# Softmax division moved ahead of the transposes, and the product with the values turned around

## The chip, the core and the metric

The kernel runs on one core of a Trainium2 chip. The metric is the device time of one execution in microseconds (us). Three timed runs of the kernel before gave 3299.60, 3299.02 and 3291.29 us, median 3299.02.

## The reference, cut to what matters

The program is a small hybrid model over `x` of 16 sequences x 256 tokens x 256 channels, in float32. Four residual layers follow each other: causal attention, a routed spline layer, a gated delta-rule attention with 16 heads of 128, and the routed spline layer again. The change is in the first layer only:

```
h    = layernorm(x)                                # 16 x 256 x 256
qkv  = h @ w_qkv.T + b_qkv                         # 16 heads of 16
q, k = rope(q), rope(k)
att  = einsum('bhtd,bhsd->bhts', q, k) / sqrt(16)  # masked above the diagonal
prob = softmax(att, axis=-1)                       # exp(att - max) / its row sum
out  = einsum('bhts,bhsd->bhtd', prob, v)
x    = x + out.reshape(B, T, C) @ w_out.T + b_out
```

## The kernel before, in words

Every engine runs a program of its own, in the order in which it was written, and counting semaphores tie the programs together (`A[...]` for the attention stage). The attention stage takes the 16 sequences one after the other; `sequences` peels the first and the last and loops over the 14 between. What one engine does in one sequence is its function `body(b, more)`, and inside that function the order of the calls is the schedule.

A sequence has 256 queries, two tiles of 128 (`j` = 0 and 1). The 16 heads times two tiles are cut into 12 **units** (`unit(u)`). Units 0 to 3 hold four heads of tile 0, whose 128 queries see 128 keys: 4 x 128 columns. Units 4 to 11 hold two heads of tile 1, whose queries see 256 keys: 2 x 256 columns. A unit is always 128 x 512 numbers, one PSUM bank. It passes through these steps:

- `scores(u)` on TensorE (L1800 to L1819), for two units at once: a bfloat16 product that puts the mask into the banks (L1811), then the products of queries and keys (L1816), each in half of the array's rows. The two units lie side by side in `SCORE_BANKS`.
- `minima(u)` on VectorE (L1338): the row minimum of the negated scores.
- `exps(u)` on ScalarE (L908): one exponential for each head, four or two instructions, into `prob[:, u % 4]`.
- `weigh(u)` on TensorE (L1826): four transposes of `prob` into bank 6 or 7.
- `turned(u)` on ScalarE (L916): the copy into `probT`.
- `apply(u)` on TensorE (L1841): the products with the values. The turned probabilities are the standing operand (128 x 128), and 17 columns stream through: the 16 values of the head and a column of ones, which gives the row sum. A float32 product is two records in the trace.

When a tile's heads are all there, `weighted_values(j)` on VectorE takes the reciprocal of the row sums (L1344) and multiplies (L1345) into `att`. At the start of the next sequence `att_turned` transposes `att` (TensorE L1786, the copy on ScalarE L899), `project_att` multiplies by `w_out` (L1793, L1795), and `residual_a` on VectorE adds the result to the stream (L1320).

In the same bodies run two other strands. The next sequence is prepared: `normalised`, `tokens`, `queries_keys`, `values_in`, `rope`, `rotated` and `turned_in`. And the routing of the sequence before is worked out: `examined(0)` to `examined(5)` on VectorE, `signs` on ScalarE, and on GpSimd three calls for each sequence, `scales` (L689 to L695, five small instructions), `add_normed` (L700) and `routed_part` (L704). GpSimd does nothing else in this stage.

## Time and profile before

| | |
|---|---|
| timed runs, median (lowest to highest) | 3299.02 us (3291.29 to 3299.60) |
| profiled execution, its own time | 3290.8 us |
| its span in the trace | 3288.9 us |
| mean granted TensorE clock over the span | 0.951 |
| attention stage (start of the span to the last residual) | about 659 us |
| one sequence at full clock | 37.80 us |
| TensorE, VectorE, ScalarE, GpSimd busy in it | 37.10, 22.96, 22.15, 4.35 us |

A matmul's record includes its way through the array, so TensorE's busy time says little of how near it is to its peak. What it does say here is that the records follow each other with no gap. The numbers before an engine's name in a timeline are the start and the length in us. "idle before" is the time in which the engine had nothing to run, and the arrow names the instruction whose end ended it. A granted clock of 1.00 is the upper of the two levels, 2.4 GHz, and 0.50 is 1.2 GHz.

### The profile page before, as it was taken

How to read it: one execution, taken by the hardware profiler on the slowest of the kernel's cores; microseconds unless marked ns; L12 is line 12 of the kernel's file. 1: busy time of each engine (PE TensorE's matmuls, PEld its weight loads, DVE VectorE, ACT ScalarE, POOL GpSimd, SP SyncE). 2: the span in 40 equal slices, each digit the busy share in tenths (PEclk: the TensorE clock that was granted, in tenths of full speed). 3: DMA queues.
4: the chain of work that ended last, by engine and by line, in shares of the span. 5: the costliest groups of instructions: out<-in, count | busy, mean ns of one | idle time of the engine just before them, and what ended most of it. 6: DMA issues, size and time to landing. Idle time of an engine off the chain costs nothing.

```text
span 3288.9 us, 60848 instructions
## 1 busy us (share of the span) xinstructions
PE 2928.9 (89%) x19888; PEld 2424.0 (74%) x19888; DVE 2503.2 (76%) x6373; ACT 2093.2 (64%) x4556; POOL 1808.7 (55%) x1913
## 2 busy tenths in 40 slices
PE   4999999945669999999999999999999999987863
PEld 3777777734558888888888888888888888865652
DVE  4556665574668788788888888888888888889986
ACT  2555655523447777777777777777777777754531
POOL 1111111132677667676676767768676686766442
PEclk9999999957889999999999999999999999989985
DMA  2000000002575656746656566566666566543311
GB/s 94 1 0 0 0 0 0 1 26 74 162 201 165 194 181 176 208 142 200 199 165 197 159 195 194 163 195 177 181 188 184 174 176 196 162 131 91 102 34 51
DMA packets 572119, 422.72 MB, mean 129 GB/s; under 512 B 228691, under 2 KB 475219, under 8 KB 571734
## 3 DMA queue, kind: packets, MB, share of 16 engines
q1 hardware_dynamic: 571862, 419.51, 44.0%
q8 instruction: 135, 2.21, 0.3%
q14 instruction: 122, 1.00, 0.1%
HBM read 276.39 MB, written 143.01 MB: 128 GB/s over the span
## 4 chain that ended last, share of the span: by engine, by line
PE 73%; DVE 12%; POOL 7%; ACT 3%; issue 3%; DMA 1%; SPq 0%; DVEq 0%; POOLq 0%; ACTq 0%
PE bank L1987 25%; PE bank L2038 15%; PE bank L2135 6%; PE bank L1841 5%; POOL oT L805 4%; PE bank L2043 3%; PE bank L1753 3%; PE bank L1816 3%; PE bank L1826 3%; PE bank L2018 2%; PE bank L2026 1%; ACT oT L1092 1%; DVE acc L1534 1%; PE bank L1795 1%; PE bank L1811 1%
## 5 line engine op out<-in xcount | busy, mean ns | idle before, releaser
L772 POOL TENSOR_TENSOR acc<-acc,shifted 128x510 f32<-128x510 f32 x384 | 585.6, 1527 | 553.7 <-DVE acc L1534 550.5
L1534 DVE SCALAR_TENSOR_TENSOR acc<-bank,conv_w,acc 128x254 f32<-128x254 f32 (+1 forms) x1536 | 628.6, 471 | 98.5 <-ACT acc L1022 95.1
L1987 PE MATMUL bank<-x_k,w_kq 128*128 128x256 f32 x2048 | 503.6, 391 | 13.0 <-DMA x_k<-xT_scratch 8.9
L1020 ACT ACTIVATE shifted<-bank,conv_w 128x255 f32<-128x255 f32 x768 | 367.0, 478 | 217.9 <-issue 147.3
L1022 ACT ACTIVATE acc<-bank,conv_b,conv_w 128x256 f32<-128x256 f32 x768 | 439.9, 573 | 0.0
L1987 PEld LDWEIGHTS bank<-x_k,w_kq 128*128 128x128 f32 x2048 | 378.4, 194 | 80.8 <-issue 31.8
L789 POOL TENSOR_TENSOR inv<-inv,outer 128x30 f32<-128x30 f32 (+14 forms) x480 | 258.4, 538 | 37.6
L2135 PE MATMUL bank<-w_o,oT 128*128 128x256 f32 x1024 | 246.3, 385 | 33.5 <-POOL oT L805 33.5
L786 POOL TENSOR_TENSOR outer<-inv 128x30 f32<-128x30 f32 (+14 forms) x480 | 236.2, 492 | 30.6 <-DMA inv<-L_scratch 2.8
L1987 PE MATMUL bank<-x_g,w_g 128*128 128x256 f32 x1024 | 251.1, 389 | 0.0
L2018 PE MATMUL bank<-kq 128*128 128x256 f32 x1024 | 244.4, 382 | 5.1 <-ACT kq L1032 4.0
L2135 PEld LDWEIGHTS bank<-w_o,oT 128*128 128x128 f32 x1024 | 190.6, 191 | 77.8 <-issue 52.1
L689 POOL TENSOR_TENSOR frs<-fvar,half_neg 128x2 f32<-128x2 f32 (+1 forms) x27 | 26.2, 970 | 393.5 <-DVE fvar L1254 393.5
L805 POOL TENSOR_TENSOR oT<-oT,gT 128x512 f32<-128x512 f32 x128 | 205.6, 1625 | 63.2 <-ACT oT L1092 63.2
L1987 PE MATMUL bank<-x_v,w_v 128*128 128x256 f32 x1024 | 234.7, 381 | 3.4 <-DVE acc L1534 3.0
L1841 PEld LDWEIGHTS bank<-vx,probT 128*128 128x128 f32 x1536 | 189.1, 192 | 37.4 <-issue 31.0
L908 ACT ACTIVATE prob<-bank,row_min 128x256 f32<-128x256 f32 (+1 forms) x512 | 179.7, 446 | 55.3 <-DVE row_min L1338 55.3
L1046 ACT COPY vn<-bank 128x512 f32<-128x512 f32 x128 | 74.2, 586 | 219.1 <-PE bank L2026 219.0
L1557 DVE TENSOR_TENSOR LM<-bank,dec 128x512 f32<-128x512 f32 x256 | 164.3, 680 | 62.1 <-PE bank L2018 61.9
L1987 PEld LDWEIGHTS bank<-x_v,w_v 128*128 128x128 f32 x1024 | 189.2, 190 | 29.7 <-issue 7.0
L2018 PEld LDWEIGHTS bank<-kq 128*128 128x128 f32 x1024 | 187.2, 192 | 27.0 <-ACT kq L1032 5.7
L1987 PEld LDWEIGHTS bank<-x_g,w_g 128*128 128x128 f32 x1024 | 189.4, 195 | 23.8 <-issue 2.4
(235 smaller groups left out, 6539.9 us busy)
## 6 DMA issues: line engine op xcount, KB each, us to landing
abc<-decay_scratch SPq DMA_DIRECT2D x64, 512.0 KB, 6.0
q_scratch<-kq SPq DMA_DIRECT2D x64, 512.0 KB, 6.9
L_scratch<-LM SPq DMA_DIRECT2D x64, 512.0 KB, 3.5
M_scratch<-LM SPq DMA_DIRECT2D x64, 512.0 KB, 6.7
LTm<-L_scratch SPq DMA_DIRECT2D x64, 512.0 KB, 4.5
MTm<-M_scratch SPq DMA_DIRECT2D x128, 256.0 KB, 4.3
kqm<-q_scratch SPq DMA_DIRECT2D x64, 512.0 KB, 4.1
k_scratch<-knw SPq DMA_DIRECT2D x64, 258.0 KB, 4.8
```

The lines of the kernel that those rows point to most:

```text
L772: pool.tensor_tensor(dst, dst, shifted[:, u % 2, :, 1:], ALU.add).then_inc(Z["sumk" if u < 4 else "sumv"], 1)
L786: pool.tensor_tensor(prod, block3[:, 0:t, t:t + 1].broadcast_to([P, t, w]), block3[:, t:t + 1, t + 1:].broadcast_to([P, t, w]), ALU.mult). ...
L789: pool.tensor_tensor(block3[:, 0:t, t + 1:], block3[:, 0:t, t + 1:], prod, ALU.add).then_inc(Z["cut"], 1)
L805: pool.tensor_tensor(oT[:, c], oT[:, c], gT[ph % 2][:, :, c * P:(c + 1) * P], ALU.mult).then_inc(Z["oG"], 1)
L1020: act.activation(shifted[:, u % 2, i % 2, 1:], pj[:, 0:SEQ - 1], ACT.Copy, scale=conv_w[:, kind, bass.ds(head, 1), TAPS - 2:TAPS - 1].rear ...
L1022: act.activation(acc[:, kind, i], pj, ACT.Identity, scale=conv_w[:, kind, bass.ds(head, 1), TAPS - 1:TAPS].rearrange("p a b -> p (a b)"), ...
L1534: dve.scalar_tensor_tensor(out=acc[:, kind, i, t:], in0=pj[:, 0:SEQ - t], scalar=wcol, in1=acc[:, kind, i, t:], op0=ALU.mult, op1=ALU.add) ...
L1841: mm = pe.matmul(bank[(3, 1)[j]][:, h * (HD + 1):(h + 1) * (HD + 1)], probT[:, u % 4, (m * (j + 1) + st) * P:(m * (j + 1) + st + 1) * P], ...
L1987: mm = pe.matmul(dst[:, i * SEQ:(i + 1) * SEQ], w[:, k, head * DK:(head + 1) * DK], x[:, k, :], start=(k == 0), stop=(k == CT - 1))
L2018: mm = pe.matmul(dst[:, (i % 2) * 2 * P:(i % 2 + 1) * 2 * P], kq[:, i, c, 0, :], kq[:, i, c].rearrange("p a t -> p (a t)"), start=True, st ...
L2038: mm = pe.matmul(dst[:, i * P:(i + 1) * P], lhsT[:, i], rhs[:, i], start=True, stop=True)
L2135: mm = pe.matmul(bank[7][:, c * C:(c + 1) * C], oT[:, c, i], w_o[:, i], start=(i == 0), stop=(i == HG - 1))
```

## The change

Five things change in the attention stage, all in the functions shown above. (1) The exponentials also give their row sums (`accum_out=rsum`). (2) VectorE takes the reciprocals of two units at a time (`reciprocals(u)`, six calls for each sequence), each waiting until the second unit's exponentials are done. (3) GpSimd multiplies every unit's `prob` by its reciprocals in place (`shares(u)`, twelve calls), and `weigh(u)` now waits for that instead of for the exponentials. (4) `apply(u)` takes two units at once, with the values standing (128 x 32: 16 values and 16 zeros) and the 128 turned probabilities streaming. Its four heads lie in the four column groups of the array and write four groups of 32 partitions, so that the result is already turned. (5) `weighted_values(j)` becomes one copy into `attT`; `att`, its transposes and their copy go. GpSimd's three routing calls and parts of `examined` and `signs` stand at other places, one sequence later on GpSimd.

```diff
@@ GpSimd
-            with pool.Fori(0, SEQS) as b:
-                scales(tiles0, b, TPS)
-                add_normed(tiles0, b, b, TPS)
-                routed_part(tiles0, b, b, TPS)
+            def body(b, more):
+                def shares(u):
+                    n = len(unit(u)[0])
+                    pool.wait_ge(A["rinv"], past(UNITS // 2 * b + u // 2 + 1))
+                    x = prob[:, u % 4].rearrange("p (m s) -> p m s", m=n)
+                    pool.tensor_tensor(x, x, rinv[:, u % 4, 0:n].unsqueeze(2).broadcast_to([P, n, 4 * P // n]), ALU.mult).then_inc(A["prob"], 1)
...
@@ ScalarE
                         ins = act.activation(prob[:, u % 4, m * w:(m + 1) * w], bank[SCORE_BANKS[u % 4]][:, m * w:(m + 1) * w], ACT.Exp,
-                                             scale=-1.0, bias=row_min[:, u % 4, m:m + 1])
+                                             scale=-1.0, bias=row_min[:, u % 4, m:m + 1], accum_out=rsum[:, u % 4, m:m + 1])
...
-                if not first(b):
-                    att_turned(b - 1)
                 exps(0), exps(1)
                 turned(0), exps(2), turned(1), exps(3)
                 for pair in range(4, UNITS, 2):
                     exps(pair), turned(pair - 2)
-                    if pair == 8 and not first(b):
+                    if pair == 10 and not first(b):
                         signs(tiles0, b - 1, TPS)
                     exps(pair + 1), turned(pair - 1)
@@ VectorE
-                    av = bank[(3, 1)[j]][:, 0:HEADS * (HD + 1)].rearrange("p (h d) -> p h d", d=HD + 1)
-                    c.link(dve.reciprocal(rsum[:, j, :], av[:, :, HD]))
-                    dve.tensor_tensor(att[:, j].rearrange("p (h d) -> p h d", d=HD), av[:, :, 0:HD],
-                                      rsum[:, j, :].unsqueeze(2).broadcast_to([P, HEADS, HD]), ALU.mult).then_inc(A["att"], 1)
+                    dve.tensor_copy(attT[:, :, j * P:(j + 1) * P], bank[(3, 1)[j]][:, 0:C].rearrange("p (k t) -> p k t", k=CT)).then_inc(A["att"], 1)
+
+                def reciprocals(u):
+                    n = len(unit(u)[0])
+                    dve.wait_ge(A["exp"], past(UNITS * b + u + 2))
+                    dve.reciprocal(rinv[:, u % 4:u % 4 + 2, 0:n], rsum[:, u % 4:u % 4 + 2, 0:n]).then_inc(A["rinv"], 1)
...
@@ TensorE
                 def weigh(u):
-                    pe.wait_ge(A["exp"], past(UNITS * b + u + 1))
+                    pe.wait_ge(A["prob"], past(UNITS * b + u + 1))
...
                 def apply(u):
-                    hs, j = unit(u)
-                    pe.wait_ge(A["probT"], past(UNITS * b + u + 1))
+                    j = unit(u)[1]
+                    pe.wait_ge(A["probT"], past(UNITS * b + u + 2))
...
-                    for m, (g, r, half) in enumerate(hs):
-                        h = 4 * g + 2 * half + r
-                        for st in range(j + 1):
-                            mm = pe.matmul(bank[(3, 1)[j]][:, h * (HD + 1):(h + 1) * (HD + 1)],
-                                           probT[:, u % 4, (m * (j + 1) + st) * P:(m * (j + 1) + st + 1) * P], vx[:, st, h, :],
-                                           start=(st == 0), stop=(st == j))
-                    mm.then_inc(A["av"], 1)
+                    pairs = list(zip(unit(u)[0], unit(u + 1)[0]))
+                    for st in range(j + 1):
+                        for m, pair in enumerate(pairs):
+                            for e, (g, r, half) in enumerate(pair):
+                                q = 2 * (g % 2) + half
+                                mm = pe.matmul(bank[(3, 1)[j]][q * BLK:(q + 1) * BLK, g // 2 * P:(g // 2 + 1) * P], vx[:, st, 4 * g + 2 * half + r, :],
+                                               probT[:, (u + e) % 4, (m * (j + 1) + st) * P:(m * (j + 1) + st + 1) * P],
+                                               start=(u in (0, 4) and m < 2 and st == 0), stop=True, skip_group_check=True)
...
                 scores(0)
                 if not first(b):
-                    att_turned(b - 1), project_att(b - 1)
+                    project_att(b - 1)
                 scores(2), weigh(0), weigh(1)
                 for pair in range(4, UNITS, 2):
-                    scores(pair), apply(pair - 4), weigh(pair - 2), apply(pair - 3), weigh(pair - 1)
+                    scores(pair), weigh(pair - 2), apply(pair - 4), weigh(pair - 1)
                     if pair == 8 and more:
                         tokens(b + 1)
                 if more:
                     queries_keys(b + 1, 0)
-                apply(8), weigh(10)
+                weigh(10), apply(8)
                 if more:
                     queries_keys(b + 1, 1)
-                apply(9), weigh(11)
+                weigh(11)
                 if more:
                     values_in(b + 1)
-                apply(10), apply(11)
+                apply(10)
```

VectorE, the beginning of a sequence inside the loop, before (`row_min` are the minima, L1320 the residual):

```order
L1338 TENSOR_REDUCE row_min<-bank 128x4 [waits A_score] x2
L1320 TENSOR_TENSOR stream<-stream,bank 128x512 [waits A_yout]
L1338 TENSOR_REDUCE row_min<-bank 128x4 [waits A_score] x2
L1332 MEMSET pad 128x1 [waits A_res]
L1248 BN_STATS stats<-stream 128x6 x2
L1250 MEMSET pad 128x1 [waits R_dv]
L1252 BN_AGGR fmom<-stats 128x2 x2
L1254 TENSOR_SCALAR fvar<-fmom 128x2 [waits R_dv]
L1338 TENSOR_REDUCE row_min<-bank 128x2 [waits A_score] x2
```

The same place, and three rows more, after the change:

```order
L1351 TENSOR_REDUCE row_min<-bank 128x4 [waits A_score] x2
L1333 TENSOR_TENSOR stream<-stream,bank 128x512 [waits A_yout]
L1361 RECIPROCAL rinv<-rsum 128x8 [waits A_exp]
L1351 TENSOR_REDUCE row_min<-bank 128x4 [waits A_score] x2
L1345 MEMSET pad 128x1 [waits A_res]
L1261 BN_STATS stats<-stream 128x6 x2
L1263 MEMSET pad 128x1 [waits R_dv]
L1265 BN_AGGR fmom<-stats 128x2 x2
L1267 TENSOR_SCALAR fvar<-fmom 128x2 [waits R_dv]
L1361 RECIPROCAL rinv<-rsum 128x8 [waits A_exp]
L1351 TENSOR_REDUCE row_min<-bank 128x2 [waits A_score] x2
L1361 RECIPROCAL rinv<-rsum 128x2x2 [waits A_exp]
```

The minima of a pair of units stood behind nothing of the pair before; now a reciprocal that waits for the exponentials of the pair before stands ahead of them.

TensorE, the first pass of the loop over pairs (`scores(4)` and what follows), before:

```order
L1816 MATMUL bank<-kT,qT 128x256 x4
L1833 ISA [waits A_probT]
L1841 MATMUL bank<-vx,probT 128x17 [waits A_attT,A_v]
L1841 MATMUL bank<-vx,probT 128x17 x3
L1822 REGISTER_ALU
L1826 MATMUL bank<-ident,prob 128x128 [waits A_probT,A_exp]
L1826 MATMUL bank<-ident,prob 128x128 x3
L1841 MATMUL bank<-vx,probT 128x17 [waits A_probT]
L1841 MATMUL bank<-vx,probT 128x17 x3
L1822 REGISTER_ALU
L1826 MATMUL bank<-ident,prob 128x128 [waits A_probT,A_exp]
L1826 MATMUL bank<-ident,prob 128x128 x3
```

The same place after the change:

```order
L1830 MATMUL bank<-kT,qT 128x256 x4
L1836 REGISTER_ALU
L1840 MATMUL bank<-ident,prob 128x128 [waits A_probT,A_prob]
L1840 MATMUL bank<-ident,prob 128x128 x3
L1848 ISA [waits A_probT]
L1856 MATMUL bank<-probT,vx 32x128 [waits A_v]
L1856 MATMUL bank<-probT,vx 32x128 x7
L1836 REGISTER_ALU
L1840 MATMUL bank<-ident,prob 128x128 [waits A_probT,A_prob]
L1840 MATMUL bank<-ident,prob 128x128 x3
```

The transposes now stand directly behind the scores and wait for GpSimd (`A_prob`) instead of ScalarE (`A_exp`), and one group of eight products has taken the place of two groups of four.

GpSimd, one sequence inside the loop after the change, its first part (before, it held the rows L689 to L704 alone):

```order
L715 TENSOR_TENSOR prob<-prob,rinv 128x512 [waits A_rinv] x2
L713 REGISTER_ALU
L715 TENSOR_TENSOR prob<-prob,rinv 128x512 [waits A_rinv] x2
L688 REGISTER_ALU
L689 TENSOR_TENSOR frs<-fvar,half_neg 128x2 [waits R_var]
L690 ISA
L692 TENSOR_TENSOR fvar<-frs 128x2 [waits R_rs]
L155 ISA
L693 TENSOR_TENSOR fvar<-fvar,fmom 128x2 [waits R_pl]
```

The five small instructions of `scales` now stand between the shares of unit 3 and those of unit 4.

## Rows read from the trace of the kernel before

**Rows 1.** Windows: one sequence at full clock; busy us (instructions) by engine

```profile
243.12:280.92 37.80, 37.10 (x276) 28.73 (x276) 22.96 (x59) 22.15 (x56) 4.35 (x7) 1.00 0.00 0
```

**Rows 2.** Chain of waits over the same stretch: start us, length us, what

```profile
243.12 1.09 PE bank L1816 x16
...
245.75 1.06 PE bank L1795 x4
...
255.96 0.99 PE bank L1841 x8
...
257.44 0.80 PE bank L1841 x8
...
280.92 1.09 PE bank L1816 x16
```

**Rows 3.** Timeline of the sequence before it: start us, length us, engine, line

```profile
203.02 0.60 PE L1811 MATMUL bank<-maskd,identb 128*128 128x512 bf16 x2
...
204.75 1.29 DVE L1338 TENSOR_REDUCE row_min<-bank 128x4 f32<-128x512 f32 x2 [2.72 <-PE bank L1816]
...
211.22 1.15 ACT L908 ACTIVATE prob<-bank,row_min 128x128 f32<-128x128 f32 x4
...
212.68 0.71 POOL L689 TENSOR_TENSOR frs<-fvar,half_neg 128x2 f32<-128x2 f32 x1 [21.60 <-DVE fvar L1254]
...
214.28 0.86 POOL L695 TENSOR_TENSOR frs<-fvar,half_neg 128x2 f32<-128x2 f32 x1
...
216.50 1.29 DVE L1338 TENSOR_REDUCE row_min<-bank 128x2 f32<-128x512 f32 x2 [1.39 <-PE bank L1816]
...
217.98 0.59 ACT L916 COPY probT<-bank 128x512 f32<-128x512 f32 x1
...
218.46 0.84 ACT L908 ACTIVATE prob<-bank,row_min 128x256 f32<-128x256 f32 x2
...
218.59 0.63 PE L1826 MATMUL bank<-ident,prob 128*128 128x128 f32 x4
...
220.54 1.29 DVE L1338 TENSOR_REDUCE row_min<-bank 128x2 f32<-128x512 f32 x2 [0.61 <-PE bank L1816]
...
221.26 0.84 ACT L908 ACTIVATE prob<-bank,row_min 128x256 f32<-128x256 f32 x2 [1.42 <-DVE row_min L1338]
...
222.02 0.58 ACT L916 COPY probT<-bank 128x512 f32<-128x512 f32 x1
...
223.17 0.69 DVE L1274 TENSOR_TENSOR sgn<-sgn,sl_sign 128x512 f32<-128x512 f32 x1 [1.34 <-ACT sgn L895]
...
224.62 0.29 DVE L1276 TENSOR_REDUCE csc<-tsc 128x16 f32<-128x128 f32 x1
...
232.32 0.63 PE L1826 MATMUL bank<-ident,prob 128*128 128x128 f32 x4
...
242.51 0.60 PE L1811 MATMUL bank<-maskd,identb 128*128 128x512 bf16 x2
```

**Rows 4.** Groups by form: count | busy us, mean ns | idle us before

```profile
L704 POOL TENSOR_TENSOR pick<-xf,onehot 128x512 f32<-128x512 f32 x1 | 1.1, 1096 | 11.5 <-DVE onehot L1287 11.5
L1344 DVE RECIPROCAL rsum<-bank 128x16 f32<-128x16 f32 x2 | 0.5, 252 | 0.8 <-PE bank L1841 0.8
L955 ACT ACTIVATE ln_neg<-ln_w 128x1 f32<-128x1 f32 x1 | 0.2, 216 | 0.0
```

**Rows 5.** Chain of waits in the third layer: products in four column groups

```profile
1116.79 0.57 PE bank L2043 x16
```

**Rows 6.** Timeline just behind the attention stage, GpSimd and VectorE

```profile
662.55 1.26 POOL L700 TENSOR_TENSOR stream<-stream,z 128x512 f32 x1
662.69 1.79 DVE L1267 SCALAR_TENSOR_TENSOR xf<-z,frs,gam 128x256 f32<-128x256 f32 x2 [0.94 <-POOL frs L695]
```

**Rows 7.** Windows of 4 us inside that sequence; behind GpSimd's count stands PEclk

```profile
223.00:227.00 4.00, 4.00 (x36) 3.40 (x35) 3.57 (x8) 3.08 (x9) 0.00 (x0) 1.00 0.00 0
227.00:231.00 4.00, 4.00 (x12) 1.99 (x12) 0.45 (x2) 1.37 (x4) 1.09 (x1) 0.65 0.00 0
```

More of the change, by code:

```diff
@@ L274, in program @@
         probT = sa("probT", [P, 4, 512])
-        rsum = sa("rsum", [P, TPS, HEADS])
-        att = sa("att", [P, TPS, C])
+        rsum = sa("rsum", [P, 4, 4])
+        rinv = sa("rinv", [P, 4, 4])
         attT = sa("attT", [P, CT, SEQ])
@@ L354, in program @@
             "xn", "xTp", "xT", "qkv", "rope", "v", "rotp", "qkT", "score", "low", "exp", "pT",
-            "probT", "av", "att", "attTp", "attT", "yout", "res", "var", "rstd")}
+            "rinv", "prob", "probT", "av", "att", "yout", "res", "var", "rstd")}
         R = {k: sem("R_" + k) for k in (
@@ L707, in routed_part @@
                                    ALU.mult).then_inc(R["pick0"], 1)
-            with pool.Fori(0, SEQS) as b:
-                scales(tiles0, b, TPS)
-                add_normed(tiles0, b, b, TPS)
-                routed_part(tiles0, b, b, TPS)
+            def body(b, more):
[4 more added lines that the diff above has]
+                    pool.tensor_tensor(x, x, rinv[:, u % 4, 0:n].unsqueeze(2).broadcast_to([P, n, 4 * P // n]), ALU.mult).then_inc(A["prob"], 1)
+                shares(0), shares(1), shares(2), shares(3)
+                if not first(b):
+                    scales(tiles0, b - 1, TPS)
+                shares(4), shares(5), shares(6), shares(7)
+                if not first(b):
+                    add_normed(tiles0, b - 1, b - 1, TPS)
+                shares(8), shares(9), shares(10), shares(11)
+                if not first(b):
+                    routed_part(tiles0, b - 1, b - 1, TPS)
+            sequences(pool, lambda: None, body)
+            scales(tiles0, SEQS - 1, TPS)
+            add_normed(tiles0, SEQS - 1, SEQS - 1, TPS)
+            routed_part(tiles0, SEQS - 1, SEQS - 1, TPS)
             def scatter(turn, s):
@@ L877, in values_in @@
                 for j in range(TPS):
-                    act.copy(vx[:, j, :, 0:HD], bank[4][:, j * C:(j + 1) * C].rearrange("p (h d) -> p h d", d=HD)).then_inc(A["v"], 1)
+                    d = vx[:, j]
+                    values = bass.AP(tensor=d.tensor, offset=d.offset, ap=[list(d.ap[0]), [4 * HD, HEADS // 2], [3 * HD, 2], [1, HD]])
+                    act.copy(values, bank[4][:, j * C:(j + 1) * C].rearrange("p (a r d) -> p a r d", r=2, d=HD)).then_inc(A["v"], 1)
             def turned_in(b, j):
@@ L895, in signs @@
                 act.activation(T["sgn"][:, 0:w], T["xf"][:, 0:w], ACT.Sign).then_inc(R["sign"], 1)
-            def att_turned(b):
-                act.wait_ge(A["attTp"], past(b + 1))
-                act.copy(attT[:].rearrange("p k t -> p (k t)"), bank[3][:]).then_inc(A["attT"], 1)
             def body(b, more):
@@ L1209, in _ @@
             base_a = base
-            PER_A = 4
+            PER_A = 2
             def normalised(b):
@@ L1350, in body @@
                     residual_a(b - 1)
+                reciprocals(0)
                 minima(2), minima(3)
                 examined(0)
+                reciprocals(2)
                 minima(4), minima(5)
-                examined(1)
                 if more:
                     normalised(b + 1)
+                reciprocals(4)
                 minima(6), minima(7)
-                examined(2)
+                examined(1)
+                reciprocals(6)
                 weighted_values(0)
                 minima(8), minima(9)
+                examined(2)
+                reciprocals(8)
+                minima(10), minima(11)
                 examined(3)
-                minima(10), minima(11)
+                reciprocals(10)
                 examined(4)
@@ L1780, in rotated, with project_att @@
                     mm.then_inc(A["rotp"], 1)
-            def att_turned(b):
+            def project_att(b):
                 pe.wait_ge(A["att"], past(2 * b + 2))
-                for k in range(CT):
-                    for j in range(TPS):
-                        mm = pe.transpose(bank[3][:, k * SEQ + j * P:k * SEQ + (j + 1) * P], att[:, j, k * P:(k + 1) * P], ident[:])
-                mm.then_inc(A["attTp"], 1)
-            def project_att(b):
-                pe.wait_ge(A["attT"], past(b + 1))
                 for j in range(TPS):
@@ L1869, in _ @@
             sequences(pe, start, body)
-            att_turned(SEQS - 1), project_att(SEQS - 1)
+            project_att(SEQS - 1)
             def select(turn):
```

9 lines of the change are left out of this document (4 added, 5 removed).

## The prediction, made before the changed kernel ran

> **What bounds the kernel now.** I read the windows first, over one sequence from the start of its scores to the start of the next one's. TensorE has records for 37.10 of 37.80 us, VectorE 22.96, ScalarE 22.15, GpSimd 4.35, at a granted clock of 1.00 [rows 1]. Then the chain of waits over the same stretch: it stays on TensorE's own instructions, from 243.12 to 280.92, and leaves it once, between the end of the scores (244.21) and the first product with `w_out` (245.75), where four transposes of `att` and a copy on ScalarE stand [rows 2]. So TensorE's length of work is the period, and everything else hides behind it. Last the timeline, for what the others would need if TensorE were faster: how long after an instruction on one engine the next one can begin on another. Of the fifteen distances from one sequence to the next twelve are 37.8 us like this one, the first is 35.8, and two are 39.5; one of these two, from 203.02 to 242.51, is the one shown [rows 3], and its extra 1.7 us is a stretch in which the granted clock fell [rows 7].
>
> **What the change takes off TensorE.** Two groups of `apply` in one pass over a pair of units cost 0.99 + 0.80 = 1.79 us; the 0.99 holds some 0.19 us for coming from the half-array scores [rows 2]. The new form stands in the third layer already, four column groups, 128 streaming: sixteen records, which is what a new `apply` has, in 0.57 us [rows 5]. I add 0.20 for leaving that form, the size of the 0.99 against 0.80, and take 0.77. The 0.19 behind the scores stays, now on the transposes. A pass saves 1.79 - 0.19 - 0.77 = 0.83 us, six passes 5.0. The transposes of `att`, their copy and the hand-overs save another 1.54 - 0.21 = 1.3 (the gap above, less the bias product that stays). TensorE's work falls from 37.8 to about 31.4 us.
>
> **What it puts on the way of a unit.** Before, a unit's transposes waited for its own exponentials. Now they wait for the exponentials of both units of the pair, a reciprocal on VectorE, and one (first unit) or two (second) multiplications on GpSimd. Durations:
> - Reciprocal: 0.25 us (128x16; now 128x8 and 128x4, so it can only be less) [rows 4].
> - `shares`: 128x512 with one operand repeated. The nearest row is 1.096 us, also with a repeated operand [rows 4]; with two full operands it is 1.26 [rows 6]. I take 1.09, and 1.15 from one to the next. Hand-overs: 0.05 to VectorE, 0.15 to GpSimd (each of its instructions here carries register work), 0.10 to TensorE, estimates from the gaps between an end and the next start in the timeline. From the end of the second unit's exponentials: transposes of the first unit 1.59 + 0.05 us later, of the second 1.15 later still.
> - Row sums from the exponentials: no row shows it. At least 0: the sum may come free with the pass. At most an instruction of its own, 0.216 us for 128x1 [rows 4], with the overlap of two neighbours lost, which I estimate at 0.10 (the second of two begins 0.76 / 2 after the first, and both together take 0.84): 0.31. I take a small instruction that itself overlaps its neighbour, 0.216 less 0.10: 0.12 for each exponential.
> - Exponentials of a unit: four 1.15 us, next instruction after about 1.02; two 0.84, next after 0.76 (221.26 to 222.02) [rows 3]. With 0.12 each: 1.63/1.50 and 1.08/1.00.
> - Minimum to its exponentials 0.72 (220.54 to 221.26). Transposes to the copy 0.67 (0.63 and 0.04). Copy to the next exponentials 0.48 (217.98 to 218.46). Transposes of a second unit, through the next scores, to the next minimum 1.95 (218.59 to 220.54) [rows 3].
>
> **The walk through one sequence**, from the mask of `scores(0)`, 203.02 in the trace. Each engine in its written order:
> - First minimum 1.73 (204.75). Exponentials 0 and 1 from 2.45 to 5.58. Reciprocal 5.63, GpSimd from 6.03. Transposes 0 at 7.22, 1 at 8.37. TensorE has done the projection and `scores(2)` by 5.7 and waits.
> - ScalarE's order puts copy 0 ahead of exponentials 2, and copy 1 ahead of exponentials 3: copy 0 at 7.89, exponentials 2 at 8.37, copy 1 at 9.87, exponentials 3 from 10.35 to 11.98. Reciprocal 12.03. Transposes 2 at 13.6. TensorE finished `scores(4)` near 10.3 and waits 3.3 us. Transposes 3 at 14.86 (behind `apply`), minimum 6 at 16.81. Before: 216.50 - 203.02 = 13.48. **3.3 us behind.**
> - Minima 4 and 5 stand behind the reciprocal of pair 2 on VectorE, so exponentials 4 begin at 13.0 only, copy 2 at 14.29, exponentials 5 end at 15.85. GpSimd meanwhile has `scales` behind shares 3: 14.67 plus 2.46 (212.68 to 215.14, [rows 3]), and takes shares 4 at 17.2. Transposes 4 at 18.4, 5 at 19.64, minimum 8 at 21.59. Before: 220.54 - 203.02 = 17.52. **4.1 behind.** Queued behind GpSimd's `scales` are thus all transposes of the pair, with the copies and exponentials behind them.
> - Copy 4 at 19.07, exponentials 7 from 19.55 to 20.63, transposes 6 at 22.27, 7 at 23.51, then `tokens` 0.44, minimum 10 at 25.90. Two passes of 4.0 to 4.3 us: no shorter than the 4.04 (216.50 to 220.54) of before.
> - Exponentials 10 at 26.62, copy 8 at 27.62, `signs` to 28.75 (0.63: in the trace it lies between the copy at 222.02 and VectorE's instruction at 223.17). The reciprocal of pair 10 stands behind `examined(3)` on VectorE, which waits for `signs` and takes 1.74 (223.17 to 224.91): 30.55. Transposes 10 at 32.14. TensorE, with the projection of the next queries done at 30.4, waits 1.7.
> - From transposes 10 to the next sequence: before 242.51 - 232.32 = 10.19. `apply(9)` goes (0.80), the last two shrink from 1.69 to 0.77, `apply(8)` comes in (0.77): 9.24. Next sequence at **41.4**.
>
> A period of 41.4 for 37.8 is +3.6 us; sixteen of them 57, less some 2 for the first (no projection) and the last (one transposition group less): +55. I add 4 for clock falls (below). On the profiled execution's 3290.8 that is 3350; the median of runs lies 8 above that execution, and its fellows lie at both levels, so I add half: **3354 us**.
>
> **The bounds of the unknown terms.** Some 20 exponentials lie on this walk. At 0 for the row sum the walk loses 2.4 us less what the residual then holds: 39.3, +24 us in all, 3319. At 0.31 it gains 3.8: 45.2, +118, 3413. GpSimd at 1.26 with seven shares on the walk adds 1.2 a sequence, +19 us.
>
> **A rule on the shared port.** Behind the attention stage VectorE's two `xf` instructions, two inputs from SBUF each, took 1.79 us together beside a GpSimd multiplication of 1.26, the first beginning 0.14 after it [rows 6]; alone I reckon them 0.87. One was held until GpSimd ended. The new shares put twelve such multiplications beside `examined(2)`, `examined(4)` and the rope. On the walk only `examined(2)` is touched, and has 2 us of slack beside the exponentials; behind `reciprocals(10)` the stretched ones lie beside 9 us of TensorE work. I price it at up to 0.5 a sequence, 8 us, in the range. The Trainium skill, "SBUF — State Buffer", section "Who interferes with whom", says that a VectorE instruction with two SBUF inputs and a GpSimd instruction that reads SBUF exclude each other for whole instructions. By that rule, the rows agree; it speaks against this change, whose GpSimd work runs some 14 us of every sequence.
>
> **A rule on the clock.** The granted clock fell to 0.50 near 228, right after TensorE had run 17-column products and transposes only, though it had no gap [rows 7]. Transposes stay in the new kernel, and before transposes 2 TensorE now waits 3.3 us. I take four falls more than the two of before, each with part of its 1.7 us on the walk: 4 us; if it fell in every sequence, 16 x 1.7 = 27. The Trainium skill, "TensorE: Matmul & The Clock Gate", section "Part 4: PE-mode transpose", says that transposes don't count as busy as other products do. By that rule the loss would be nearer the 27, and the row at 227 agrees with its direction.
>
> **Rivals.**
> - *The waits hide, TensorE stays the bound* (the other side). For it: no other engine is over 61% busy before [rows 1], GpSimd would be at 18 of 31 us, and the column groups do run side by side [rows 5]. The period falls to 31.4: 6.4 x 16 = 102 off, 3190. Against it: it needs a unit's way from scores to transposes under about 3.2 us, and the exponentials, reciprocal and one share alone are 4 in [rows 3, 4]. It decides where TensorE meets each transpose already fed. Chance 0.06.
> - *The way is shorter than I reckon*: row sums free, and hand-overs or shares shorter by a tenth each on some ten links. 38.0 a sequence, within 10 us of before. 0.09 for no change and 0.05 for a gain between it and the first rival.
> - *It is worse*: row sums at 0.2 or more, GpSimd and VectorE holding each other, the clock falling in most sequences. 43.5 and 1.5 for the clock: 16 x 7.2 = 115, 3410. Chance 0.15.
> - *The change doesn't do what it says*: column groups one after another, 16 records at 0.10 = 1.7 us for each `apply`. It would mostly fall into the waits, since TensorE has 10 us to spare in 41; counted with the one above.
>
> **How the numbers follow.** The forecast, slower through the new waits, has 0.65 and its own range 3319 to 3390 (row sums between 0 and 0.25). A difference of 0.3%, 10 us, is about what a measurement of this kernel tells from none. Slower 0.65 + 0.15 = 0.80, the same 0.09, faster 0.11. The range 3300 to 3405 leaves out the two kinds of gain, most of no change and a part of the worst case, some 0.2.
>
> **What would show it.** Right: a sequence takes 39 to 44 us, TensorE's transposes have idle time before them that GpSimd's share ends, the longest before units 2, 4 and 10; VectorE's minima of a pair wait behind the reciprocal; shares near 1.1 us; `apply` some 0.8 us a pair; the third layer unchanged. Wrong: a period under 37.8, or exponentials that take no longer and waits before transposes under 1 us, or the loss outside the attention stage.

## Result: 1.0% slower, and what the trace after shows

The changed kernel takes 3327.60 us (median of 4 runs, 3326.72 to 3328.88), the kernel before 3296.72 (3291.29 to 3299.6) beside it: ratio 1.010, 95% interval 1.0087 to 1.0113. The direction and the mechanism were as forecast (3354, range 3300 to 3405). The time is 26 us below the forecast, which is much beside a loss of 31 us. The profiled execution has a span of 3324.9 us against 3288.9, +36.0.

Windows of the changed kernel, two sequences that follow each other, from the mask of `scores(0)` to the next one; columns as in [rows 1]:

```profile
178.47:217.61 39.14, 31.03 (x272) 19.80 (x271) 26.84 (x63) 24.84 (x87) 16.76 (x19) 1.00 0.00 0
217.61:258.01 40.40, 32.46 (x271) 20.67 (x270) 26.58 (x63) 24.84 (x87) 16.75 (x19) 0.96 0.00 0
```

Against [rows 1], TensorE is no longer full: it has records for 31.03 of 39.14 us, where it had 37.10 of 37.80. The instruction counts on ScalarE have gone from 56 to 87 (32 of them are the row sums) and GpSimd's busy time from 4.35 to 16.76. No engine is full: the period is a chain of waits. Of the fifteen periods after, three are 39.14 us (the clean length), eleven are 40.2 to 41.4, each with a stretch of lower granted clock, and the first is 43.6 with three. Their sum is 606.2 us against 568.4, +37.8. Everything behind the attention stage, the third layer included, has kept its length. The two windows are equally long, before and then after:

```profile
700.00:3280.00 2580.00, 2300.27 (x15400) 1941.01 (x15400) 2098.63 (x5331) 1728.19 (x3653) 1719.70 (x1756) 0.95 0.55 160
```
```profile
736.00:3316.00 2580.00, 2304.44 (x15400) 1944.26 (x15400) 2099.51 (x5334) 1729.85 (x3650) 1722.29 (x1756) 0.95 0.55 160
```

The same number of matmuls (15400) in the same 2580 us, 36 us later. So the loss lies in the attention stage.

Timeline of the clean sequence, 178.47 to 217.61 (start, length, engine, line, operation; in brackets the idle time before it and what ended that). It answers to [rows 3]:

```profile
178.47 0.60 PE L1825 MATMUL bank<-maskd,identb 128*128 128x512 bf16 x2
...
180.20 1.29 DVE L1351 TENSOR_REDUCE row_min<-bank 128x4 f32<-128x512 f32 x2 [1.87 <-PE bank L1830]
...
183.86 0.20 DVE L1361 RECIPROCAL rinv<-rsum 128x8 f32<-128x8 f32 x1 [0.28 <-ACT prob L924]
184.14 2.04 POOL L715 TENSOR_TENSOR prob<-prob,rinv 128x512 f32<-128x512 f32 x2 [12.15 <-DVE rinv L1361]
...
185.24 0.66 PE L1840 MATMUL bank<-ident,prob 128*128 128x128 f32 x4 [1.01 <-POOL prob L715]
...
185.93 0.59 ACT L932 COPY probT<-bank 128x512 f32<-128x512 f32 x1 [2.10 <-PE bank L1840]
...
186.41 0.37 ACT L924 ACTIVATE prob<-bank,row_min 128x128 f32<-128x128 f32 x1
...
189.85 0.20 DVE L1361 RECIPROCAL rinv<-rsum 128x8 f32<-128x8 f32 x1 [3.14 <-ACT prob L924]
189.97 1.27 DVE L1351 TENSOR_REDUCE row_min<-bank 128x2 f32<-128x512 f32 x2
190.13 2.04 POOL L715 TENSOR_TENSOR prob<-prob,rinv 128x512 f32<-128x512 f32 x2 [3.95 <-DVE rinv L1361]
...
191.23 0.66 PE L1840 MATMUL bank<-ident,prob 128*128 128x128 f32 x4 [3.05 <-POOL prob L715]
...
192.13 0.75 POOL L689 TENSOR_TENSOR frs<-fvar,half_neg 128x2 f32<-128x2 f32 x1
...
193.46 0.18 DVE L1361 RECIPROCAL rinv<-rsum 128x4 f32<-128x4 f32 x1 [0.82 <-ACT prob L924]
...
194.45 2.04 POOL L715 TENSOR_TENSOR prob<-prob,rinv 128x512 f32<-128x512 f32 x2
...
195.54 0.66 PE L1840 MATMUL bank<-ident,prob 128*128 128x128 f32 x4 [1.22 <-POOL prob L715]
```

Three things stand in it. TensorE's idle time before the first transposes of a pair is ended by GpSimd's share: 1.01, 3.05 and 1.22 us here, 8.1 us in the whole sequence. At 189.85 VectorE had been idle for 3.14 us. In the last 1.7 of them the scores of unit 4 were there (their products begin at 187.04 and take 1.13 us), but VectorE was waiting for the exponentials of unit 3, and the minimum of unit 4 follows only at 189.97. And the reciprocal of pair 4 is done at 193.64, but GpSimd takes up the shares at 194.45, behind `scales` (from 192.13).

What the clock does in the next sequence: its windows up to the fall and over it (behind GpSimd's count stands the granted clock), and in the timeline the last product before and the transposes of unit 2:

```profile
217.61:230.70 13.09, 8.69 (x68) 5.80 (x68) 6.27 (x17) 9.84 (x42) 3.47 (x4) 1.00 0.00 0
230.70:234.10 3.40, 3.40 (x27) 2.19 (x27) 1.26 (x3) 2.23 (x8) 3.09 (x7) 0.50 0.00 0
```
```profile
226.18 1.14 PE L1830 MATMUL bank<-kT,qT 64*128 64x256 f32 x8
...
230.37 0.88 PE L1840 MATMUL bank<-ident,prob 128*128 128x128 f32 x4 [3.05 <-POOL prob L715]
231.17 1.08 PE L1856 MATMUL bank<-probT,vx 128*32 128x128 f32 x16
```

TensorE idles 3.05 us for shares 2, starts, and 0.3 us later is granted 0.50 (1.2 GHz) for 3.4 us: the sixteen records of `apply` take 1.08 us there instead of 0.65. In the fifteen periods before there were two such falls (6.8 us in all), now there are fourteen (51 us at the lower level). From the fourth period on nine periods have one; each of these falls begins 0.3 to 1.5 us after the start of transposes 2, and costs its sequence 1.1 to 1.3 us. The three clean periods have the same wait of 3.05 us and no fall.

### The profile page after: what moved, and what is told of

It reads as the page before. It is cut to its first block, busy times and chain, and to the rows that moved or that the text cites. A ratio compares the mean times of both kernels' runs of the same rounds, so it can differ in the third digit from the quotient of the medians.

```text
span 3324.9 us, 61496 instructions
## 1 busy us (share of the span) xinstructions
PE 2842.9 (86%) x19824; PEld 2288.3 (69%) x19824; DVE 2559.0 (77%) x6437; ACT 2138.0 (64%) x5052; POOL 2010.4 (60%) x2105
## 4 chain that ended last, share of the span: by engine, by line
PE 58%; DVE 14%; issue 12%; POOL 11%; ACT 3%; DMA 1%; SPq 0%; POOLq 0%; DVEq 0%; ACTq 0%
PE bank L2003 25%; PE bank L2054 15%; PE bank L2151 6%; POOL oT L823 4%; PE bank L2059 3%; POOL prob L715 3%; PE bank L2034 2%; PE bank L2042 1%; ACT oT L1105 1%; DVE acc L1555 1%; POOL acc L790 1%; PE bank L2141 1%; POOL inv L807 1%; POOL outer L804 1%; PE bank L2049 1%
## 5 line engine op out<-in xcount | busy, mean ns | idle before, releaser
L715 POOL TENSOR_TENSOR prob<-prob,rinv 128x512 f32<-128x512 f32 x192 | 196.5, 1045 | 378.7 <-DVE rinv L1361 378.7
L924 ACT ACTIVATE prob<-bank,row_min 128x256 f32<-128x256 f32 (+1 forms) x512 | 210.7, 431 | 81.2 <-DVE row_min L1351 81.2
L1840 PE MATMUL bank<-ident,prob 128*128 128x128 f32 x768 | 132.8, 298 | 131.7 <-POOL prob L715 131.7
L1840 PEld LDWEIGHTS bank<-ident,prob 128*128 128x128 f32 x768 | 86.4, 147 | 199.9 <-POOL prob L715 186.8
```

Source lines behind the costliest of these rows:

```text
L715: pool.tensor_tensor(x, x, rinv[:, u % 4, 0:n].unsqueeze(2).broadcast_to([P, n, 4 * P // n]), ALU.mult).then_inc(A["prob"], 1)
```

## The experiments

Times are medians of at least four runs. The ratio is to the kernel before, which ran beside each group: 3296.7 us beside the changed kernel, 3294.2 beside e1 to e4, 3294.0 beside e5 to e8, 3293.6 beside e9 and e10. Differences between groups are therefore good to some 3 us; the periods come from the traces and are sharper. A "clean" period is one without a fall of the clock, and the falls are those in the fifteen periods of the profiled execution. e1, e2, e3, e9 and e10 leave the division out, so their output is not the reference's.

| | us | ratio to before (95%) | clean period | falls |
|---|---|---|---|---|
| changed kernel | 3327.6 | 1.010 (1.0087 to 1.0113) | 39.14 | 14 |
| e1 no sums, no shares | 3177.3 | 0.965 (0.963 to 0.9662) | 30.67 | 0 |
| e9 sums, reciprocals, no shares | 3220.4 | 0.978 (0.9764 to 0.9797) | 33.06 | 0 |
| e10 shares beside the way, no sums | 3195.8 | 0.970 (0.9688 to 0.9721) | 31.98 | 1 |
| e2 all of it beside the way | 3243.1 | 0.985 (0.9837 to 0.987) | 34.83 | 1 |
| e3 no row sums | 3305.7 | 1.004 (1.0022 to 1.005) | 38.05 | 9 |
| e4 products in the wait | 3310.6 | 1.005 (1.0037 to 1.007) | 39.13 | 2 |
| e5 exponentials first | 3293.9 | 1.000 (0.9996 to 1.0015) | 37.94 | 5 |
| e6 `scales` split | 3328.8 | 1.011 (1.0093 to 1.0127) | 38.90 | 13 |
| e7 one reciprocal per unit | 3282.2 | 0.996 (0.9947 to 0.9975) | 37.12 | 8 |
| e8 all orders | 3241.4 | 0.984 (0.9826 to 0.9859) | 34.64 | 2 |

**e1, the fast part alone.** Only the new `apply` with its standing values stays; row sums, reciprocals and shares go.

```diff
-    pool.tensor_tensor(x, x, rinv[...]..., ALU.mult)          # shares
-    activation(..., Exp, ..., accum_out=rsum[:, u % 4, m:m + 1])
+    activation(..., Exp, ...)
-    dve.reciprocal(...)
-    pe.wait_ge(A["prob"], past(UNITS * b + u + 1))
+    pe.wait_ge(A["exp"], past(UNITS * b + u + 1))
```

> The new product with the values and the copy into attT alone: no row sums, no reciprocals, no multiplications on GpSimd, and the transposes wait for the exponentials as before. The division is left out, so the output is not the reference's. Theory (the new product takes 6 us of TensorE work off a sequence, and the loss comes from the way of a unit through reciprocal and GpSimd): a sequence takes 31.5 to 34 us instead of 37.8, the kernel 3190 to 3235 us. Rival 1 (the column groups gain little beside other forms of product): 3270 to 3300. Rival 2 (the loss comes from the other order of products and transposes on TensorE, and not from the division): 3300 to 3330 here too.

3177.3 us. TensorE is the bound again, one sequence:

```profile
177.16:207.83 30.67, 30.38 (x271) 19.90 (x271) 22.42 (x58) 21.48 (x55) 4.39 (x7) 1.00 0.00 0
```

TensorE has records for 30.38 of 30.67 us. The period is 7.1 us shorter than before, with no fall of the clock, and the kernel is 13 us faster than the low end of what I had expected. Both rivals fall. The new product with its turned output, with no division at all, is worth 117 us; what the division adds to it costs 150.

**e2, all the added work beside the way.** Everything stays, but the multiplications run on buffers of their own and the transposes wait for the exponentials.

```diff
-    x = prob[:, u % 4]...; pool.tensor_tensor(x, x, rinv[...], ALU.mult)
+    pool.wait_ge(A["prob"], past(UNITS * b + u))
+    pool.tensor_tensor(side_out..., side..., side_r[...], ALU.mult)
-    pe.wait_ge(A["prob"], ...)
+    pe.wait_ge(A["exp"], ...)
```

> The changed kernel with its row sums, reciprocals and all twelve GpSimd multiplications for each sequence, of the same shape and at the same places, but these work on a buffer of their own that nobody reads, and the transposes wait for the exponentials. The division is left out, so the output is not the reference's. It has all the added work, and the shared port between GpSimd and VectorE is as busy as in the changed kernel; only the wait for the reciprocal and GpSimd is gone. Theory (the wait): 33 to 36 us for a sequence, 3210 to 3265 us. Rival (the added work and the port hold VectorE up): within 15 us of the changed kernel's 3327.

3243.1 us, as the first theory has it: the added work costs 66 us over e1 when nobody waits for the shares, and 84 more when the transposes do. Of these 84, some 17 are the falls of the clock (e4). The chain is the larger part of the loss, but not all. In e2 TensorE's idle time, 4.1 us a sequence, is ended mostly by ScalarE's exponentials and copies.

**e9 and e10, which part of the 66.** e9 is e1 with row sums and reciprocals back; e10 is e2 without them.

> Row sums from the exponentials and the reciprocals stand where the changed kernel has them, with their waits in VectorE's order, but there are no shares on GpSimd and the transposes wait for the exponentials (the division is left out). Between the kernel without any of the three (3177, 30.67 us a sequence) and the one with all of them beside the way (3243, 34.83) lie 4.16 us a sequence. Theory: most of it is order, since the minima of a pair wait behind a reciprocal that waits for both units' exponentials, and 0.09 us for each of the exponentials: about 34 us a sequence, 3230 (3220 to 3240). Rival: most of it is GpSimd's work holding VectorE and the other way round; then this kernel is near 3190 (3180 to 3200).

> The twelve multiplications run on GpSimd on buffers of their own, each pair started by its exponentials, but there are no row sums and no reciprocals, and the transposes wait for the exponentials (the division is left out). Theory, that the cost beside the way is order and row sums: GpSimd's work costs next to nothing by itself, about 31.2 us a sequence, 3187 (3177 to 3200). Rival, that GpSimd and VectorE hold each other: 33.5 to 34.5 us a sequence, 3222 to 3240.

e9 takes 3220.4 us and e10 3195.8, both inside the ranges of the first theory, and both rivals fall. Row sums and reciprocals in their order cost 2.39 us a sequence and 43 us in all, shares that nobody waits for 1.31 and 18; both together 4.16 and 66. The first theory holds for two thirds, but "next to nothing" for GpSimd's work was wrong. What the shares do to VectorE stands in its groups over 320 us, first without shares (e9), then with shares and no sums (e10):

```profile
L1278 DVE SCALAR_TENSOR_TENSOR xf<-z,frs,gam 128x256 f32<-128x256 f32 x20 | 8.7, 478 | 0.0
...
L1226 DVE TENSOR_SCALAR xn<-stream,moments,rstd 128x256 f32 x20 | 7.3, 407 | 0.0
L1281 DVE TENSOR_TENSOR xf<-xf,bet 128x512 f32<-128x512 f32 x10 | 6.9, 692 | 0.3
```
```profile
L1286 DVE SCALAR_TENSOR_TENSOR xf<-z,frs,gam 128x256 f32<-128x256 f32 x20 | 18.6, 970 | 0.0
L1289 DVE TENSOR_TENSOR xf<-xf,bet 128x512 f32<-128x512 f32 x11 | 15.5, 1411 | 0.4
L1234 DVE TENSOR_SCALAR xn<-stream,moments,rstd 128x256 f32 x20 | 14.5, 769 | 0.0
...
L1278 DVE TENSOR_SCALAR z<-stream,fmom,frs 128x256 f32 x20 | 7.3, 407 | 0.0
```

The same instructions take about twice as long (mean 478 to 970 ns, 407 to 769, 692 to 1411) when GpSimd multiplies beside them. `z` in e10 has the form of `xn`, but runs beside no share, and keeps its 407 ns.

**e3, no row sums.** `accum_out` goes and `rsum` is set to ones; reciprocals, shares and all waits stay.

```diff
-    activation(..., Exp, ..., accum_out=rsum[:, u % 4, m:m + 1])
+    activation(..., Exp, ...)
```

> The changed kernel without the row sums from the exponentials: the reciprocals read ones, so the division is left out in value, but reciprocals, multiplications and all waits stay. In the trace of the changed kernel an exponential with its sum takes 0.09 us more than one without, and some 20 stand on the way through a sequence. Theory (the way of a unit is the period): 20 x 0.09 = 1.8 us a sequence, 29 us in all, 3298 (3290 to 3306). Rival (ScalarE has room, the sums cost nothing): 3327.

3305.7, 22 us off where I had expected 29, at the end of the range; the rival (nothing changes) falls. Clean periods are 1.09 us shorter. At 0.09 us each that is the worth of about 12 exponentials on the path, not the 20 that I had counted. The remaining gain goes with the falls, 9 instead of 14.

**e4, work for TensorE in the wait.** Twenty products into an unused half bank, behind `scores(4)`, before the transposes of unit 2.

```diff
     scores(pair)
+    if pair == 4:
+        pe.wait_ge(A["res"], past(b))
+        for _ in range(20):
+            pe.matmul(bank[1][:, C:2 * C], identb[:], maskb[:], start=True, stop=True)
     weigh(pair - 2), ...
```

> The changed kernel with 20 bfloat16 products of 128x256 into a free half of bank 1, behind scores(4), where TensorE waits 3.05 us for the transposes of unit 2 and after which the granted clock falls in three of four sequences. They take 2.2 us and nobody reads them. Theory (the falls come from that wait and cost 1.3 us each): the falls in the attention stage go from 14 to 2 to 4, and 11 x 1.3 = 14 us are saved, 3313. Rival (the falls cost nothing, the way of a unit hides them, or they come from the transposes elsewhere): 3327 or a little more.

In the timeline the products fill the wait and the transposes come after the share exactly as before:

```profile
222.79 2.36 PE L1871 MATMUL bank<-maskb,identb 128*128 128x256 bf16 x20
224.81 2.04 POOL L715 TENSOR_TENSOR prob<-prob,rinv 128x512 f32<-128x512 f32 x2 [3.95 <-DVE rinv L1361]
225.91 0.66 PE L1840 MATMUL bank<-ident,prob 128*128 128x128 f32 x4 [0.76 <-POOL prob L715]
```

The period is 39.13 in every sequence from the second on, the falls drop from 14 to 2, and the time by 17.0 us to 3310.6, close to the 3313 expected. So the falls are worth 17 us, and they go when the wait is filled: the transposes are the same in both, so these alone do not bring them. Whether it is the wait by itself, or the wait together with the transposes behind it, this run does not tell apart.

**e5, ScalarE's order.** Exponentials of a pair side by side, copies behind.

```diff
-    exps(0), exps(1)
-    turned(0), exps(2), turned(1), exps(3)
+    exps(0), exps(1), exps(2)
+    turned(0), exps(3), turned(1)
...
-    exps(pair), turned(pair - 2)
+    exps(pair), exps(pair + 1), turned(pair - 2)
-    exps(pair + 1), turned(pair - 1)
+    turned(pair - 1)
```

> The changed kernel with one order changed, on ScalarE: the exponentials of a pair stand together, ahead of both copies of the pair before (and exponentials 2 ahead of copy 0), so that no exponential waits for a transpose that waits for GpSimd. Nothing else. Theory (the way of a unit, with copy 0 ahead of exponentials 2, is the period): reciprocal 2 comes 1.5 us sooner and each later pass is 0.2 to 0.3 shorter, some 2.2 us a sequence, 3292 (3280 to 3310). Rival (GpSimd's own work and its place behind VectorE's reciprocals bound the period): within 5 us of 3327.

3293.9, 33.7 off, which is the time expected, but not by the sum expected. The clean period is 1.20 us shorter (39.14 to 37.94), where I had 2.2; the rest of the gain goes with the falls, 5 instead of 14, which I had not counted. In a sequence that begins at 210.31:

```profile
216.83 0.37 ACT L924 ACTIVATE prob<-bank,row_min 128x128 f32<-128x128 f32 x1 [1.16 <-DVE row_min L1351]
...
220.25 0.20 DVE L1361 RECIPROCAL rinv<-rsum 128x8 f32<-128x8 f32 x1 [1.70 <-ACT prob L924]
...
221.63 0.66 PE L1840 MATMUL bank<-ident,prob 128*128 128x128 f32 x4 [1.62 <-POOL prob L715]
```

Exponentials 2 start 6.52 us into the sequence instead of 7.94, and no longer wait for copy 0, which waits for a share. The transposes of unit 2 wait 1.62 us instead of 3.05.

**e6, `scales` split, a miss.** Its first instruction stays behind shares 3, the other four go behind shares 5.

```diff
     shares(0), shares(1), shares(2), shares(3)
-    scales(tiles0, b - 1, TPS)
-    shares(4), shares(5), shares(6), shares(7)
+    scales(tiles0, b - 1, TPS, (0,))
+    shares(4), shares(5)
+    scales(tiles0, b - 1, TPS, (1, 2))
+    shares(6), shares(7)
```

> The changed kernel with GpSimd's `scales` cut in two: its first power stays behind the shares of unit 3, the other four instructions go behind those of unit 5. In the changed kernel's trace the shares of unit 4 begin 0.66 us later than their reciprocal allows, because of `scales`. Theory: 0.66 x 16 = 10 us less, 3317 (3310 to 3322). If the delay is given back at a later wait (the reciprocal of the next pair): 3327.

3328.8, no gain in runs that spread over 9 us (3324.1 to 3333.6). The clean sequence from 216.76 shows where it stays:

```profile
232.02 2.04 POOL L717 TENSOR_TENSOR prob<-prob,rinv 128x512 f32<-128x512 f32 x2 [0.84 <-DVE rinv L1366]
232.66 1.29 DVE L1356 TENSOR_REDUCE row_min<-bank 128x2 f32<-128x512 f32 x2 [0.72 <-PE bank L1835]
...
233.38 0.47 ACT L929 ACTIVATE prob<-bank,row_min 128x256 f32<-128x256 f32 x1 [1.18 <-DVE row_min L1356]
...
234.30 0.58 ACT L937 COPY probT<-bank 128x512 f32<-128x512 f32 x1
...
235.84 0.18 DVE L1366 RECIPROCAL rinv<-rsum 128x4 f32<-128x4 f32 x1 [1.25 <-ACT prob L929]
```

Shares 4 start at 15.26 instead of 15.98, 0.72 earlier. But the minimum of unit 6 (15.90 against 15.88) comes from scores ahead of those transposes, and copy 4 stands behind exponentials 6 on ScalarE, so reciprocal 6 is only 0.23 earlier (19.08 against 19.31), and the period 0.24 (38.90). Over sixteen sequences that would be 4 us, less than the runs can show.

**e7, a reciprocal for each unit.** The waits of a pair go; shares of the first unit need only its own exponentials.

```diff
-    pool.wait_ge(A["rinv"], past(UNITS // 2 * b + u // 2 + 1))
+    pool.wait_ge(A["rinv"], past(UNITS * b + u + 1))
-    dve.wait_ge(A["exp"], past(UNITS * b + u + 2))
-    dve.reciprocal(rinv[:, u % 4:u % 4 + 2, 0:n], ...)
+    for v in (u, u + 1):
+        dve.wait_ge(A["exp"], past(UNITS * b + v + 1))
+        dve.reciprocal(rinv[:, v % 4, 0:n], ...)
```

> The changed kernel with a reciprocal for each unit instead of each pair, at the same places: the first unit of a pair no longer waits for the exponentials of the second. Twelve small VectorE instructions instead of six. By the walk: transposes 2 come 2.3 us sooner, transposes 3 1.5, `scales` on GpSimd then holds shares 4 and 5 back, transposes 10 come 1.9 sooner behind examined(3). Period 37.2 us instead of 39.1 without clock falls, some 31 us, 3296 (3280 to 3310). Rival (VectorE's order, reciprocal ahead of the next minima, is what binds and not the pairing): above 3315.

3282.2, 45 us off and faster than the kernel before. The clean period is 37.12 us, the 37.2 expected; what exceeds the 32 us expected goes with the falls, 8 instead of 14. From 243.48 on:

```profile
252.58 0.18 DVE L1362 RECIPROCAL rinv<-rsum 128x4 f32<-128x4 f32 x1 [0.85 <-ACT prob L924]
252.84 1.04 POOL L715 TENSOR_TENSOR prob<-prob,rinv 128x512 f32<-128x512 f32 x1 [2.04 <-DVE rinv L1362]
253.93 0.65 PE L1841 MATMUL bank<-ident,prob 128*128 128x128 f32 x4 [1.14 <-POOL prob L715]
```

Reciprocal 2 comes at 9.10 instead of 11.38, transposes 2 at 10.45 instead of 12.76, waiting 1.14 us.

**e8, all orders together.** e5, e6 and e7, and on VectorE each reciprocal directly behind the minima that are ready, the parts of the routing behind the reciprocals.

```diff
-    minima(0), minima(1)
+    minima(0), minima(1), reciprocals(0)
...
-    reciprocals(0)
-    minima(2), minima(3)
+    reciprocals(1), minima(2), minima(3), reciprocals(2)
...
-    minima(10), minima(11)
+    minima(10), minima(11), reciprocals(10), reciprocals(11)
```

> All of it together: a reciprocal for each unit, exponentials of a pair ahead of the copies, `scales` cut in two, and VectorE's order rewritten so that every reciprocal stands directly behind what it needs and each part of `examined` behind a reciprocal, with examined(3) behind the last. The arithmetic is that of the changed kernel. Theory (waits between engines, not work, cost what the new product saved): the period comes near to that of the kernel with the added work but no wait (34.8 us) or under it, 33 to 36, 3225 to 3265 us, faster than both kernels. Rival (the extra work on VectorE and GpSimd with the port between them bounds it): above 3280.

3241.4 us, ratio 0.984: 86 us faster than the changed kernel and 53 to 55 than the one before. One sequence:

```profile
231.63:266.27 34.64, 30.99 (x272) 19.89 (x271) 26.56 (x71) 24.46 (x87) 16.72 (x19) 1.00 0.00 0
```

It is as short as e2 (34.83), in which nobody waits for a share. The chain through GpSimd is not hidden, though: TensorE still waits 2.9 us in this sequence for shares, 0.92 at most, where it waited 8.1 in the changed kernel. That the two are equally long is no proof that only the added work is left, since e2 keeps the old order. Both falls left lie in the first period. The single gains are 33.7, -1.2 and 45.4, 78 together; with the new order on VectorE it is 86. The first and the third each hold some of the same falls. In clean periods the three give 1.20 + 0.24 + 2.02 = 3.46 us and e8 4.50.

## Why the prediction was right, and where its sizes were off

**What bounds it, and what TensorE saves: right.** TensorE's work fell, and the transposes wait for GpSimd. I put it at 31.4 us; e1 shows 30.67. The next work starts 0.58 us after the sixteen records (191.81 to 192.39), and the 0.20 that I added for leaving the form does not show: 0.19 too much, six times, 1.1 us. The whole was off by 0.7, so 0.4 of another term went the other way; which one was not looked for. The rival of column groups one after another (I wrote 1.7 us; 16 x 0.10 is 1.6) falls with the 0.58.

**The new chain: right, link by link.** Offsets into the clean sequence, predicted against measured: reciprocal 0 5.63, 5.39; transposes 0 7.22, 6.77; exponentials 2 8.37, 7.94; reciprocal 2 12.03, 11.38; transposes 2 13.6, 12.76; minimum 6 16.81, 15.88; transposes 4 18.4, 17.07; minimum 8 21.59, 20.20; reciprocal 10 30.55, 28.90; transposes 10 32.14, 30.25; next sequence 41.4, 39.14. The order of events is as walked. Before transposes 2 TensorE waits 3.05 us, for 3.3. The sign that the longest waits stand before units 2, 4 and 10 holds for two of them: behind 3.05 and 1.22 come 1.09 before unit 8 and 1.01 before unit 0, and unit 10 has 0.92, for 1.7. That the walk is the path is shown by e5 and e7, which take away orders named there and shorten the period by 1.20 and 2.02 us. One reading of my own offsets was off: from minimum 6 to minimum 8 they give 4.78 us, where I wrote 4.0 to 4.3; the trace has 4.32.

**Mis-sized terms.** The walk came out 2.26 us too long. These terms all erred to that side:
- Shares: 2.04 us for two and a mean of 1045 ns, for 1.09 with a pitch of 1.15. From the start of the reciprocal to the transposes it is 1.38 us for 1.59, and the second unit comes 1.00 behind the first for 1.15. The row with the repeated operand [rows 4] was the right neighbour; the pitch that I added to it was not there.
- Row sums: a second instruction in the trace, but it costs the next exponential only 0.09 us (from one to the next it is 0.46 instead of 0.37 in the 128x256 form, 0.34 instead of 0.25 in the 128x128 form), for 0.12. e3 shows 1.09 us a sequence in all; my 20 exponentials at 0.12 were 2.4.

```profile
190.67 0.47 ACT L924 ACTIVATE prob<-bank,row_min 128x256 f32<-128x256 f32 x1 [0.86 <-DVE row_min L1351]
191.04 0.19 ACT L924 ACTIVATION_READ_ACCUMULATOR prob<-bank,row_min 128x1 f32 x1
191.14 0.47 ACT L924 ACTIVATE prob<-bank,row_min 128x256 f32<-128x256 f32 x1
```

- Reciprocal: 0.20 and 0.18 for 0.25.
- `scales`: it held back shares 4 as forecast, 0.8 us behind their reciprocal. But that it was worth removing was wrong (e6): behind it copy 4 meets exponentials 6 in any case. A link that ends last is not always worth its whole length.

**Falls of the clock: too few.** The term was four more falls at 1 us; the trace has twelve more, and e4 prices them at 17 us. In the changed kernel they come behind the wait of 3 us that I named. e4 fills this wait with products, keeps the transposes and loses twelve falls; e1 and e9, where TensorE never waits over 0.7 us in a later sequence, have none. The Trainium skill, "TensorE: Matmul & The Clock Gate", section "Part 4: PE-mode transpose", says that transposes don't count as busy as other products do. The direction agrees; that the transposes alone do it, e4 speaks against. The loss lies between my 4 us and the 27 of a fall in every sequence. The length of the longest wait does not order the falls: e5 has three in its later periods, 1.7 to 1.9 us after the start of transposes 10, which waited 1.67 us, and e7 has six with no wait over 1.5. The kernel before has two with no gap at all. What decides stays open.

**The port.** I priced it up to 0.5 us a sequence, 8 us, in the range only. e10 has 1.31 us and 18 us for GpSimd's work beside a TensorE that waits for none of it. Whether all of that is the stretched VectorE instructions was not tried apart. The 2 us of slack that I gave `examined(2)` are not there either: in the clean sequence its `xf` takes 1.89 us, and reciprocal 8 starts at 202.42, 0.69 us after the end of unit 9's exponentials, where the reciprocals of pairs 4 and 6 need 0.12 and 0.13. Little of it is passed on, since copy 8 stands behind exponentials 10. I had taken only instructions with two inputs from SBUF to be held; in e10 `xn`, with one such input and two scalars, nearly doubles too (407 to 769 ns). By the Trainium skill, "SBUF — State Buffer", section "Who interferes with whom", `tensor_scalar` can enter a mode that takes the shared pair of ports as well; the trace agrees with 769 ns for `xn` beside shares and 407 for `z` without. I had read only its line on two inputs.

**The sum.** Clean periods are 1.34 us longer where I had 3.6: 21 us over sixteen instead of 57. Falls give 17 instead of 4. Together 38, against +36.0 in the profiled span and +30.9 in the medians. So the forecast came within 26 us by two errors of opposite sign, the one of 36 and the other of 13. That they partly cancel is luck: with the falls priced right the forecast would have been 3367. The rival of waits that hide (3190) is not reached by the change. That e1 has 3177 shows only what TensorE's work allows when the division is left out. "No change" needed 38.0 a sequence; the kernel without row sums has 38.05 and is at 1.004.

## What to carry to other kernels

When work leaves the engine that bounds a kernel, and is paid for with a hop over two other engines, walk one period in the written order of all engines before counting busy time: here TensorE's saving of 7.1 us a sequence was more than lost, 4.2 us to the added work and its order on VectorE and ScalarE (e2) and 4.3 to the wait for GpSimd's shares, with no engine but TensorE over 70% busy. If a walk shows the loss to be order (an in-order engine that waits for a pair before it does work that is ready), move the order before giving up the change: one reciprocal per unit, exponentials ahead of copies and each reciprocal directly behind what it needs turned 1.0% slower into 1.6% faster. And judge an order only by the next thing that is late behind it: splitting `scales` freed 0.72 us and brought 0.24.

## What the runs showed of the hardware that I had not expected

- The row sum of an exponential is an instruction of its own in the trace (0.19 to 0.26 us) that overlaps its neighbours and puts the next exponential 0.09 us later.
- A VectorE instruction with one input from SBUF and two scalars takes longer beside a GpSimd multiplication, as one with two inputs does: `xn` 407 to 769 ns on average (e9 against e10). A minimum that reads a bank does not: mean 682 and 684 ns.
- Twenty idle-time products of 2.36 us in all, whose results nobody uses, took away 12 of 14 falls of the granted clock and 17 us (e4).
- A wait of 3.05 us is not always followed by a fall: of the twelve periods from the fourth on, nine have one and three have none.
